# TensorE's sum of state 4 in front of the turns of state 9's products

## The chip, the core and the metric

The kernel runs on one core of a Trainium2 chip. Five engines work side by side, each through its own instruction list in order, and meet at semaphores: TensorE (PE in the profile; its weight loads are PEld), VectorE (DVE), ScalarE (ACT), GpSimd (POOL) and SyncE (SP), which here only issues transfers. The metric is device time in microseconds of one execution; lower is better.

## The reference

Two selective-scan layers (Mamba) run over the rows and over the columns of a 4x128x32x32 input, their outputs are added to the input, and a block of two normalised 3x3 convolutions follows. The loop that matters is the scan. For each of 16 states n of a channel:

```python
def step(h, inp):
    dt_t, B_t, C_t, x_t = inp
    dA = jnp.exp(dt_t[:, :, None] * A)
    h = dA * h + (dt_t * x_t)[:, :, None] * B_t[:, None, :]
    return (h, jnp.einsum('bdn,bn->bd', h, C_t))
...
y = jnp.transpose(ys, (1, 0, 2)) + xc * D_skip
y = y * jax.nn.silu(z)
return jnp.einsum('ble,de->bld', y, W_out)
```

So per state there is a decay exp(dt*A), an input u*B with u = dt*x, a scan h = decay*h + input along time, a product with C, and a sum over the 16 states.

## The kernel before

**Items and states.** The tokens are cut into chunks of 512, and each chunk is done for both layers: 16 items (`ITEMS`), k = 0 to 15, with 16 states each. A state is a tile of 128 partitions x 1024 (two halves of 256 inner channels, 512 tokens). States are numbered through, n = 16k + s; below, "scan 9" is state s = 9 of the item at hand. The loop `for k in range(ITEMS - 1)`, which every engine has in its own form, runs 15 items; item 15 has code of its own. While item k is scanned, the projections of item k + 1 are prepared (convolution taps, z, dt, B, C).

**What a state takes.** The decay is an exponential on ACT (L743, L754). The input comes in one of two ways. For seven "plain" states POOL multiplies u by a B row spread over all partitions (`times_b`, L646; states 4 and 5, and 10 and 11, in one instruction of 2048). For the nine "turned" states (1, 3, 6, 7, 8, 9, 12, 14, 15) ACT makes token-major products (L774), and PE transposes them into a pair of PSUM banks (`turn_input`, L1245, eight transposes; "turn 9" below). DVE scans (L1024). The product with C is POOL's for eleven states (`times_c`, L657, mostly in pairs: 0 and 1, 2 and 3, 4 and 5, 9 and 10, 11 and 12) and DVE's for states 6, 7, 8, 14 and 15 (L1034). PE adds the state into y with matmuls against an identity (`sum_states`, L1252; "sum 4" is that of state 4).

**What orders it.** Every engine's order is written out by hand. Three resources tie them:

- There are two pairs of PSUM banks for scans, used by turns (n modulo 2). Turn 9 writes the pair that state 7 used, so it waits until DVE has read state 7's scan out of it (`wait_pair_free`, `output_dve`); turn 12 waits for scan 10.
- There are ten slots for state tiles. Whoever fills state n's slot waits until PE has summed state n - 10 (`wait_slot_free`, `summed`). For state 0 of item k + 1 that is state 6 of item k.
- A sum waits for the product with C (`wait_output`); sums 4 and 5 wait for the same POOL instruction.

POOL's list for one item is: product of u and B for states 4 and 5 (L646), C for the pairs up to state 5 (three L657), inputs 10 and 11, input 13, then u of the next item (`make_u`, L668) and a small memset (L670), the input of state 0 of the next item (`times_b(n + NST)`, L646), C for 9 and 10, 11 and 12, 13, and the input of state 2.

PE's list around the change, in words: sums 2 and 3; the dt projection of the next item (`project_dt`, L1306); turn 9; sum 4; the transposes of B (`turn_b`, L1318); sums 5 to 8; turn 12; pieces of the output projection (from item 4 on, L1356); the transposes of u in two steps (`turn_u`, L1333), the second of which waits for ACT's copy of the first; turn 14; sum 9; two projections; turn 15.

Of the kernel before, what the change touches and what calls it, by code (L numbers as in the profile page):

```python
# [92 lines left out]
def before_turned(n):  # L93
    m = min(n, LAST - NST)
    return before(TURNED, m) + sum(s < n - m for s in LAST_TURNED)
# [36 lines left out]
def mamba_conv_kernel(nc, t, out):  # L132
# [3 lines left out]
    with ctx:  # L136
# [176 lines left out]
        def wait(eng, semaphore, count):  # L313

            if count > 0:
                eng.wait_ge(semaphore, count)

        def wait_output(eng, n):

            if by_pool(n):  # L320
                wait(eng, output_pool, pool_outputs(n + 1))
            else:
                wait(eng, output_dve, dve_outputs(n + 1))

        def wait_pair_free(eng, n):

            last = n - PAIRS
            if last < 0:
                return
            if by_pool(last):  # L330
                wait(eng, scanned, last + 1)
            else:
                wait(eng, output_dve, dve_outputs(last + 1))
# [23 lines left out]
        def tile(n):  # L357
            return state[:, n % SLOTS, :, :]
# [108 lines left out]
        def copied(g):  # L467

            mine = [q for q in range(g + 1) if (q in BY_ACT) == (g in BY_ACT)]
            return (setup_act if g in BY_ACT else setup_dve), len(mine)  # L470
# [702 lines left out]
        def _(pe):  # L1173
# [3 lines left out]
            def transposes(g):  # L1177

                what, which, sources, cols, _, _ = GROUPS[g]
                there = [q for q in range(g) if meet(q, g)]  # L1180
                if there:
                    pe.wait_ge(*copied(there[-1]))
                if what == "x":
                    pe.wait_ge(load_x[X_PIECE[which]], 16)
                if what == "tap":
                    pe.wait_ge(taps_ready, HALVES * which + target_half(g) + 1)
                if what == "z":
                    pe.wait_ge(load_taps[which], TAP_LOADS)
                if what == "small":
                    pe.wait_ge(load_small[which], SMALL_LOADS)  # L1190
                if what == "out":
                    pe.wait_ge(load_out[which], OUT_LOADS)
                for j, src in enumerate(sources):
                    rows = src.shape[0]
                    mm = pe.transpose(setup_bank(g)[0:src.shape[1], cols * j:cols * j + rows], src,
                                      ident[0:rows, 0:rows])
                mm.then_inc(setup_mm, 1)
# [38 lines left out]
            def turn_input(n):  # L1236

                if n >= LAST:
                    return
                j = before_turned(n)  # L1240
                wait(pe, product_ready, BLOCKS * (j + 1))
                wait_pair_free(pe, n)
                for blk in range(BLOCKS):
                    for h in range(HALVES):
                        mm = pe.transpose(pair[n % PAIRS][:, h, 128 * blk:128 * blk + 128],  # L1245
                                          product[j % PRODUCTS][:, blk, 128 * h:128 * h + 128], ident[:, :])
                mm.then_inc(turned_input, 1)

            def sum_quarter(b, h, weights, source, first, last):

                rows = slice(64 * b, 64 * b + 64)
                return pe.matmul(y_sum[64 * h:64 * h + 64, b, :], weights[rows, :], source[rows, h, :],  # L1252
                                 start=first, stop=last)

            def sum_states(n):

                if n < 0:
                    return
                k, m = n // NST, n // NST % 2
                if n % NST == 0:  # L1260
                    wait(pe, gated, HALVES * k)
                    wait(pe, xc_ready, 2 * k + 2)
                    if k == 0:
                        pe.wait_ge(*copied(NG - 1))
                    if k < 2:
                        pe.wait_ge(diag_ready, HALVES * (m + 1))
                    for b, h in QUARTERS:
                        sum_quarter(b, h, d_diag[m][:, h, :], xc[m], True, False)
                wait_output(pe, n)
                for b, h in QUARTERS:  # L1270
                    mm = sum_quarter(b, h, ident2[:, :], tile(n), False, n % NST == NST - 1)
                mm.then_inc(summed, 1)

            def project_z(k, h):

                if k > 0:
                    wait(pe, xc_ready, 2 * k + h + 1)
                pe.matmul(by_sequence(z_place(k)[h]), w_z[k % 2][:, h, :], chunk_of(k, LPAD)).then_inc(z_mm, 1)  # L1278
# [17 lines left out]
            def project_dt(k):  # L1296

                wait(pe, dbc_ready, k + 1)
                if k == 0:
                    pe.wait_ge(*copied(6))  # L1300
                for h in range(HALVES):
                    for a in range(2):
                        if h == 0 and a == 1:
                            wait(pe, gate_ready, 2 * k + 2)
                        rows = slice(64 * a + BC, 64 * a + XROWS)
                        mm = pe.matmul(work[a][:, THALF * h:THALF * (h + 1)], w_dt[k % 2][rows, 128 * h:128 * h + 128],  # L1306
                                       dbc[rows, :])
                        if h == HALVES - 1:
                            mm.then_inc(dt_mm, 1)
# [50 lines left out]
            def output_piece(k, i):  # L1360

                if k < ITEMS_PER_IMAGE:
                    return
                if i == 0 and k < ITEMS - 1:
                    wait(pe, b_tok_ready, k + 2)
                mm = project_out(k // ITEMS_PER_IMAGE - 1, 2 * (k % ITEMS_PER_IMAGE) + i,
                                 work[0][:, 128 * i:128 * i + 128])
                if i == 1:
                    mm.then_inc(out_mm, 1)
# [48 lines left out]
            for k in range(ITEMS - 1):  # L1418
                n = NST * k
                if k == 0:  # L1420
                    for g in GROUPS_INSIDE[0]:
                        transposes(g)
                    for part in range(KCONV):
                        project(1, part)
                    for g in GROUPS_INSIDE[1]:
                        transposes(g)
                    turn_input(3)
                    for g in GROUPS_INSIDE[2]:
                        transposes(g)
                    for part in range(KCONV, HALVES * KCONV):  # L1430
                        project(1, part)
                else:
                    turn_input(n + 3)
                    project(k + 1, 2)
                    project(k + 1, 3)
                    project(k + 1, 7)
                sum_states(n)
                turn_input(n + 6)
                project_z(k + 1, 0)
                sum_states(n + 1)  # L1440
                turn_input(n + 7)
                project_dbc(k + 1)
                project_z(k + 1, 1)
                turn_input(n + 8)
                sum_states(n + 2)
                sum_states(n + 3)
                project_dt(k + 1)
                turn_input(n + 9)
                sum_states(n + 4)
                turn_b(k + 1)  # L1450
                sum_states(n + 5)
                sum_states(n + 6)
                sum_states(n + 7)
                sum_states(n + 8)
                turn_input(n + 12)
                output_piece(k, 0)
                turn_u(k + 1, 0)
                output_piece(k, 1)
                turn_u(k + 1, 1)
                turn_input(n + 14)  # L1460
                sum_states(n + 9)
                project(k + 2, 4)
                project(k + 2, 5)
                turn_input(n + 15)
                sum_states(n + 10)
                sum_states(n + 11)
                sum_states(n + 12)
                sum_states(n + 13)
                turn_input(n + NST + 1)
                sum_states(n + 14)  # L1470
                sum_states(n + 15)
                project(k + 2, 0)
                project(k + 2, 1)
                project(k + 2, 6)
            for s in range(NST):
                n = LAST - NST
# [85 lines left out]
```

## Time and profile before

| | |
|---|---|
| three timed runs | 829.07 us median (828.79 to 829.14) |
| profiled execution | 827.01 us, of which span 825.2 us |
| PE busy | 742.3 us (90%) |
| DVE busy | 730.6 us (89%) |
| ACT busy | 726.1 us (88%) |
| POOL busy | 693.2 us (84%) |
| mean granted TensorE clock | 0.969 |

The 15 items of the loop fill the span from about 47 to 700 us. A timeline row is one instruction, or a run of equal ones (x8), with its start, its duration, and in brackets the idle time before it and the instruction that released it. A table by windows gives the busy time of each engine in a stretch; the granted clock there is a share of 2.4 GHz, so that 0.50 is the 1.2 GHz level.

### The profile page before, as it was taken

To read this page: it belongs to the slowest core of one execution; us is meant where nothing else is said; L and a number is where in the kernel's file an instruction comes from. 1 tells how busy PE (TensorE), PEld (TensorE's weight loads), DVE (VectorE), ACT (ScalarE), POOL (GpSimd) and SP (SyncE) were. 2 spreads that over 40 slices of the span, in tenths; PEclk is the share of its full clock that TensorE was granted. 3 is DMA by queue.
4 is the path that set the end of the run, shared out by engine and by line. 5 is a ranking of instruction groups with operands and counts; after the bars stand their busy time and mean duration, and the time that the engine had idled before them with its cause. 6 is when DMAs were issued, how large, how long until landed. Compare 5 with 4: busy or idle time off the path is not lost.

```text
span 825.2 us, 13613 instructions
## 1 busy us (share of the span) xinstructions
PE 742.3 (90%) x4790; PEld 397.9 (48%) x4790; DVE 730.6 (89%) x472; ACT 726.1 (88%) x1358; POOL 693.2 (84%) x227
## 2 busy tenths in 40 slices
PE   8698889898989999989898998989999897799998
PEld 5443444443444444445444444443535444457876
DVE  4899999999999999999999999999999999795141
ACT  5999999999999999999999999999999999665050
POOL 0579999999999999999999999999999999870000
PEclk9899999999999999999999999999999999799999
DMA  7716061626253424535160616352534334000011
GB/s 205 297 49 242 29 234 47 220 100 219 78 195 102 188 111 136 186 97 200 58 232 25 231 53 218 103 214 83 194 103 166 132 122 164 1 1 1 1 39 64
DMA packets 40172, 106.04 MB, mean 128 GB/s; under 512 B 8012, under 2 KB 11176, under 8 KB 40104
## 3 DMA queue, kind: packets, MB, share of 16 engines
q1 hardware_dynamic: 38476, 104.87, 36.4%
q8 instruction: 38, 0.62, 0.3%
q10 hardware_dynamic: 1628, 0.30, 0.2%
q14 instruction: 30, 0.25, 0.1%
HBM read 102.01 MB, written 3.15 MB: 127 GB/s over the span
## 4 chain that ended last, share of the span: by engine, by line
PE 26%; DVE 23%; issue 20%; ACT 18%; POOL 12%; DMA 1%; DVEq 0%; POOLq 0%; ACTq 0%; SPq 0%
DVE state L1024 12%; PE bank L1252 8%; POOL state L657 8%; PE bank L1532 8%; DVE bank L1024 6%; ACT product L774 6%; ACT state L754 5%; PE bank L1245 4%; PE bank L1231 3%; ACT bank L743 3%; POOL state L646 3%; DVE state L1034 2%; DVE x_tok L1045 1%; DVE k_room L1045 1%; POOL u L668 1%
## 5 line engine op out<-in xcount | busy, mean ns | idle before, releaser
L657 POOL TENSOR_TENSOR state<-state,wide 128x2048 f32<-128x2048 f32 (+1 forms) x104 | 407.0, 3946 | 13.9 <-DVE state L1024 13.9
L1252 PE MATMUL bank<-state,ident 64*64 64x512 f32 x2048 | 264.1, 626 | 16.3 <-POOL state L657 16.3
L646 POOL TENSOR_TENSOR state<-u,wide 128x1024 f32<-128x1024 f32 (+1 forms) x77 | 248.6, 3250 | 6.6 <-PE bank L1252 4.3
L774 ACT ACTIVATE product<-u_tok,b_tok 128x256 f32<-128x256 f32 x588 | 246.7, 500 | 2.0 <-PE bank L1245 1.8
L1024 DVE TENSOR_TENSOR_SCAN state<-bank,state 128x1024 f32<-128x1024 f32 x108 | 242.9, 2272 | 0.9 <-ACT bank L743 0.8
L754 ACT ACTIVATE state<-dt,a_neg 128x512 f32<-128x512 f32 x294 | 192.9, 711 | 5.1 <-PE bank L1252 5.1
L1245 PEld LDWEIGHTS bank<-ident,product 128*128 128x128 f32 x1176 | 133.8, 144 | 115.0 <-issue 61.3
L1245 PE MATMUL bank<-ident,product 128*128 128x128 f32 x1176 | 160.9, 281 | 31.5 <-DVE state L1034 19.9
L1024 DVE TENSOR_TENSOR_SCAN bank<-state,bank 128x1024 f32<-128x1024 f32 x76 | 171.8, 2278 | 5.2 <-PE bank L1245 5.2
L1024 DVE TENSOR_TENSOR_SCAN state<-state,bank 128x1024 f32<-128x1024 f32 x71 | 161.2, 2273 | 14.7 <-PE bank L1245 12.6
L743 ACT ACTIVATE bank<-dt,a_neg 128x512 f32<-128x512 f32 x218 | 140.9, 678 | 9.7 <-DVE state L1024 8.5
L1252 PEld LDWEIGHTS bank<-state,ident 64*64 64x64 f32 x2048 | 67.0, 136 | 131.7 <-issue 79.8
L1231 PE MATMUL bank<-x_t,w_tap 128*128 128x512 f32 x256 | 121.2, 606 | 0.2 <-DVE w_tap L526 0.2
L1034 DVE TENSOR_TENSOR state<-bank,wide 128x1024 f32<-128x1024 f32 x77 | 92.4, 1217 | 3.6
L1231 PEld LDWEIGHTS bank<-x_t,w_tap 128*128 128x128 f32 x256 | 45.0, 190 | 63.6 <-issue 63.6
L1532 PE MATMUL bank<-wide 128*128 128x512 f32 (+1 forms) x288 | 67.4, 395 | 2.4 <-ACT wide L925 1.3
L1532 PEld LDWEIGHTS bank<-wide 128*128 128x128 f32 x288 | 54.1, 189 | 15.7 <-issue 1.7
L668 POOL TENSOR_TENSOR u<-dt,xc 128x1024 f32<-128x1024 f32 x15 | 35.5, 2365 | 2.5 <-POOL state L646 2.5
L1278 PE MATMUL bank<-x_t,w_z 128*128 128x512 f32 x64 | 34.2, 617 | 0.0
L1333 PE MATMUL bank<-ident,u 128*128 128x128 f32 x128 | 20.4, 286 | 9.6 <-ACT u_tok L708 9.6
L1252 PE MATMUL bank<-xc,d_diag 64*64 64x512 f32 x128 | 18.3, 644 | 10.4 <-DVE k_room L1045 5.8
L789 ACT ACTIVATE xc<-bank,vectors 128x512 f32<-128x512 f32 x32 | 21.7, 679 | 0.9 <-PE bank L1231 0.7
(102 smaller groups left out, 456.8 us busy)
## 6 DMA issues: line engine op xcount, KB each, us to landing
wide<-bc_rows SPq DMA_DIRECT2D x159, 512.0 KB, 6.5
wide<-bc_rows SPq DMA_DIRECT2D x47, 256.0 KB, 3.8
x_t<-in_x_dram SPq DMA_DIRECT2D x4, 512.0 KB, 6.8
out_dram<-x_t SPq DMA_DIRECT2D x8, 256.0 KB, 2.0
k_room<-in_L_conv_w_dram SPq DMA_DIRECT2D x2, 576.0 KB, 6.1
bc_rows<-dbc SPq DMA_DIRECT2D x32, 32.0 KB, 1.6
state<-in_L_conv_W_in_dram SPq DMA_DIRECT2D x2, 256.0 KB, 3.8
x_tok<-in_x_dram ACTq DMA_DIRECT2D x1, 256.0 KB, 3.7
```

Of the source, the lines that this page charges most:

```text
L646: pool.tensor_tensor(tiles(group), u_for(len(group)), rows(b_wide, PLAIN.index(s), len(group)), ALU.mult).then_inc(plain_input, 1)
L657: pool.tensor_tensor(tiles(group), tiles(group), rows(c_wide, group[0] % NST, len(group)), ALU.mult).then_inc(output_pool, 1)
L668: pool.tensor_tensor(u[:, :, :], dt[m][:, :, :], xc[m][:, :, :], ALU.mult).then_inc(u_ready, 1)
L743: act.activation(pair[n % PAIRS][:, h, :], dt[k % 2][:, h, :], ACT.Exp, scale=a_neg[k % 2][:, h, s:s + 1]).then_inc(plain_decay, 1)
L754: act.activation(tile(n)[:, h, :], dt[k % 2][:, h, :], ACT.Exp, scale=a_neg[k % 2][:, h, s:s + 1]).then_inc(turned_decay, 1)
L774: act.activation(product[j % PRODUCTS][:, blk, :], u_tok[:, blk, :], ACT.Identity, scale=b_tok[k % 2][:, blk, s:s + 1]).then_inc(product_r ...
L1024: dve.tensor_tensor_scan(flat(target), flat(decay), flat(source), 0.0, ALU.mult, ALU.add).then_inc(scanned, 1)
L1034: dve.tensor_tensor(tile(n), pair[n % PAIRS], over_halves(c_wide[:, s, :]), ALU.mult).then_inc(output_dve, 1)
L1231: mm = pe.matmul(by_sequence(work[h]), w_tap[k % 2][:, h, tap, :], chunk_of(k, tap), start=(tap == 0), stop=(tap == KCONV - 1))
L1245: mm = pe.transpose(pair[n % PAIRS][:, h, 128 * blk:128 * blk + 128], product[j % PRODUCTS][:, blk, 128 * h:128 * h + 128], ident[:, :])
L1252: return pe.matmul(y_sum[64 * h:64 * h + 64, b, :], weights[rows, :], source[rows, h, :], start=first, stop=last)
L1532: mm = pe.matmul(by_row(bank[n])[:, dst, :], k_exact[layer][:, q, :], shifted(part, q)[:, src, 0:W], start=(q == TAP_ORDER[0] and part == ...
```

## The change

One call in TensorE's list moves up by one place, for each of the 15 items:

```diff
@@ -1445,8 +1445,8 @@
                 sum_states(n + 2)
                 sum_states(n + 3)
                 project_dt(k + 1)
+                sum_states(n + 4)
                 turn_input(n + 9)
-                sum_states(n + 4)
                 turn_b(k + 1)
                 sum_states(n + 5)
                 sum_states(n + 6)
```

TensorE's list at the first of these places, in item 0 (L1306 is the dt projection, L1245 with `product` the turns, L1252 with `state` the sums, L1318 the transposes of B):

```order
 L1252 MATMUL bank<-state,ident 64x512 x8
 L1306 MATMUL bank<-dbc,w_dt 128x256 x4
-L1245 MATMUL bank<-ident,product 128x128 x8
-L1252 MATMUL bank<-state,ident 64x512 x4
+L1252 MATMUL bank<-state,ident 64x512 x4
+L1245 MATMUL bank<-ident,product 128x128 x8
 L1318 MATMUL bank<-ident,dbc 128x32 x4
 L1252 MATMUL bank<-state,ident 64x512 x16
```

The sum of state 4 now stands between the dt projection and turn 9; the sums of states 5 to 8 (x16) stay behind the transposes of B.

The same place on TensorE in item 7, with the semaphores that each instruction waits for, before:

```order
L1306 MATMUL bank<-dbc,w_dt 128x256 [waits gate_ready]
L1306 MATMUL bank<-dbc,w_dt 128x256 x2
L1245 MATMUL bank<-ident,product 128x128 [waits output_dve,product_ready]
L1245 MATMUL bank<-ident,product 128x128 x7
L1252 MATMUL bank<-state,ident 64x512 [waits output_pool]
L1252 MATMUL bank<-state,ident 64x512 x3
L1318 MATMUL bank<-ident,dbc 128x32 [waits dt_ready]
```

and now:

```order
L1306 MATMUL bank<-dbc,w_dt 128x256 [waits gate_ready]
L1306 MATMUL bank<-dbc,w_dt 128x256 x2
L1252 MATMUL bank<-state,ident 64x512 [waits output_pool]
L1252 MATMUL bank<-state,ident 64x512 x3
L1245 MATMUL bank<-ident,product 128x128 [waits output_dve,product_ready]
L1245 MATMUL bank<-ident,product 128x128 x7
L1318 MATMUL bank<-ident,dbc 128x32 [waits dt_ready]
```

The wait for POOL's product (`output_pool`) has changed places with the wait for DVE's (`output_dve`). The lists of VectorE, ScalarE, GpSimd and SyncE are the same as before.

## Rows read from the trace of the kernel before

**Rows 1.** Waits, whole span: engine, line, releaser; us in total, times, longest.

```profile
PE bank L1245 <- DVE state L1034: 19.9, 15, 1.3
...
POOL state L646 <- PE bank L1252: 4.3, 10, 0.5
```

**Rows 2.** Windows: stretch, length, busy us (instructions) by engine, clock, DMA share, GB/s.

```profile
308.50:352.10 43.60, 39.43 (x276) 19.75 (x276) 42.49 (x25) 42.95 (x82) 43.37 (x14) 1.00 0.46 153
...
396.10:440.20 44.10, 40.80 (x272) 20.36 (x272) 42.56 (x25) 43.14 (x82) 43.32 (x14) 0.96 0.39 139
```

**Rows 3.** POOL timeline, quick item: start, us, instruction [idle before <- releaser].

```profile
281.32 2.36 POOL L668 TENSOR_TENSOR u<-dt,xc 128x1024 f32<-128x1024 f32 x1 [0.17 <-POOL state L646]
283.74 0.15 POOL L670 MEMSET dt<- 128x32 f32 x1
283.86 2.37 POOL L646 TENSOR_TENSOR state<-u,wide 128x1024 f32<-128x1024 f32 x1
...
324.89 2.37 POOL L668 TENSOR_TENSOR u<-dt,xc 128x1024 f32<-128x1024 f32 x1 [0.17 <-POOL state L646]
```

**Rows 4.** POOL timeline, slow item.

```profile
412.45 2.37 POOL L668 TENSOR_TENSOR u<-dt,xc 128x1024 f32<-128x1024 f32 x1 [0.17 <-POOL state L646]
414.88 0.15 POOL L670 MEMSET dt<- 128x32 f32 x1
415.58 2.36 POOL L646 TENSOR_TENSOR state<-u,wide 128x1024 f32<-128x1024 f32 x1 [0.55 <-PE bank L1252]
...
456.62 2.36 POOL L668 TENSOR_TENSOR u<-dt,xc 128x1024 f32<-128x1024 f32 x1 [0.17 <-POOL state L646]
```

**Rows 5.** PE timeline, slow item, and sums 5 to 8 of another slow item.

```profile
407.07 1.13 PE L1306 MATMUL bank<-dbc,w_dt 8*128 8x256 f32 x8
409.55 1.83 PE L1245 MATMUL bank<-ident,product 128*128 128x128 f32 x8 [1.34 <-DVE state L1034]
411.31 1.95 PE L1252 MATMUL bank<-state,ident 64*64 64x512 f32 x8
...
413.43 3.66 PE L1252 MATMUL bank<-state,ident 64*64 64x512 f32 x32
...
588.94 4.45 PE L1252 MATMUL bank<-state,ident 64*64 64x512 f32 x32
```

**Rows 6.** PE timeline, quick item: turn 9, sum 4, second half of turn_u.

```profile
321.95 1.06 PE L1245 MATMUL bank<-ident,product 128*128 128x128 f32 x8 [1.34 <-DVE state L1034]
322.95 1.09 PE L1252 MATMUL bank<-state,ident 64*64 64x512 f32 x8
...
331.86 0.66 PE L1333 MATMUL bank<-ident,u 128*128 128x128 f32 x4 [0.65 <-ACT u_tok L708]
```

**Rows 7.** Windows, turn 9 to turn_b in the slow item of rows 5.

```profile
409.50:413.40 3.90, 3.85 (x20) 1.97 (x20) 2.94 (x2) 3.87 (x6) 3.73 (x3) 0.56 1.01 282
```

**Rows 8.** DVE timeline: scans 9 and 15, quick; scans 4 and 5; scan 9, slow.

```profile
323.12 2.29 DVE L1024 TENSOR_TENSOR_SCAN state<-state,bank 128x1024 f32<-128x1024 f32 x1 [0.19 <-PE bank L1245]
...
338.36 2.30 DVE L1024 TENSOR_TENSOR_SCAN bank<-state,bank 128x1024 f32<-128x1024 f32 x1 [0.71 <-PE bank L1245]
...
351.92 4.46 DVE L1024 TENSOR_TENSOR_SCAN state<-bank,state 128x1024 f32<-128x1024 f32 x2
...
367.59 2.29 DVE L1024 TENSOR_TENSOR_SCAN state<-state,bank 128x1024 f32<-128x1024 f32 x1 [1.07 <-PE bank L1245]
```

**Rows 9.** POOL timeline: C for states 0 to 5; C for 4 and 5.

```profile
347.92 13.55 POOL L657 TENSOR_TENSOR state<-state,wide 128x2048 f32<-128x2048 f32 x3
...
400.93 4.56 POOL L657 TENSOR_TENSOR state<-state,wide 128x2048 f32<-128x2048 f32 x1
```

**Rows 10.** PE timeline: turn 9 and turn_u of item 0, a gap of item 15.

```profile
59.46 1.06 PE L1245 MATMUL bank<-ident,product 128*128 128x128 f32 x8 [1.11 <-DVE state L1034]
...
69.68 0.66 PE L1333 MATMUL bank<-ident,u 128*128 128x128 f32 x4 [2.84 <-ACT u_tok L708]
...
705.04 1.94 PE L1245 MATMUL bank<-ident,product 128*128 128x128 f32 x8 [4.68 <-DVE state L1024]
```

## The prediction

> **What bounds the kernel now.** I read the page's busy shares first (the table above): four engines are between 84% and 90% busy, so no share names the bound, and the stage has to be looked at. The stage is the main loop: 15 items of about 44 us, each the same list of work on every engine. The table of busy time by item comes next. It has two kinds of items [rows 2]. An item like the one from 308.50 lasts 43.6 us at a granted clock of 1.00; one like that from 396.10 lasts 44.1 us at a mean of 0.96, so a part of it ran at the 1.2 GHz level. GpSimd is busy 43.37 us of the first and 43.32 us of the second: its work does not grow, the other half microsecond is waiting.
>
> So GpSimd (POOL) is followed through one item of each kind. From one u (L668) to the next, POOL in the quick item takes 324.89 - 281.32 = 43.57 us [rows 3], and the only idle time noted is 0.17 us in front of u itself, which waits for POOL's own last product (three of the other quick items read the same). In the slow item it is 456.62 - 412.45 = 44.17 us [rows 4]: the same instructions, plus 0.55 us of waiting in front of the input product that follows u and the small memset. That product is state 0's of the next item; its slot is free only when TensorE has summed state 6, and the releaser named is TensorE's L1252. Over the whole span this wait occurs 10 times for 4.3 us [rows 1]. **POOL is the bound of every item, and this wait is the only thing that lengthens it.** VectorE (DVE) comes close behind: in a quick item it idles 0.19 us before scan 9 and 0.71 us before scan 15 [rows 8], so its own work is about 43.57 - 0.90 = 42.67 us an item.
>
> Why is sum 6 late in the slow items? TensorE (PE) ends the dt projection at 407.07 + 1.13 = 408.20, then idles 1.34 us until VectorE's output of state 7 frees the bank that turn 9 writes [rows 5]. This gap is there in all 15 items, 19.9 us in total [rows 1]. Behind it, the clock falls: 0.56 granted on average from 409.50 to 413.40 [rows 7]. Turn 9 takes 1.83 us, the sum of state 4 1.95 us [rows 5]; in a quick item, after the same gap of 1.34 us, they take 1.06 and 1.09 us [rows 6]. Sums 5 to 8 then begin at 413.43, four in 3.66 us, so sum 6 is done at about 415.3 and POOL, free since 414.88 + 0.15 = 415.03, goes on at 415.58. In five of the ten the low stretch lies mostly on the sums instead (they take up to 4.45 us [rows 5], turn 9 at most 1.32 us); POOL's wait is of the same size there.
>
> **The change, part by part.** It adds and removes nothing: per item one sum (eight records of 64x512) goes in front of eight transposes. DVE, ACT, POOL and SP keep their order, and neither step issues a DMA.
>
> *Sum 4 in front of turn 9.* Sum 4 needs POOL's product of the pair 4 and 5, which began at 400.93 and took 4.56 us: ready at 405.49 [rows 9], 2.7 us before PE gets there at 408.20. So it starts at once and ends at 408.20 + 1.09 = 409.29. Turn 9 cannot start before 409.55 in either order, because it waits for DVE. The sum costs nothing on the path: the gap covers it with 0.25 us to spare. Without that cover (a gap under 1.09 us) the difference would push turn 9. The narrowest of the 15 is that of item 0, 1.11 us [rows 10].
>
> *Turn 9, with the gap nearly filled.* The operation is not shown in this place without the long gap, so it is bounded: 1.06 us (quick row) to 1.83 us (slow row). I take 1.06, because the gap shrinks from 1.34 to about 0.25 us and PE works through the stretch that precedes it. The rest of the wait for turn 9 (0.19 us at least on DVE [rows 8]) stays. Its weights are the products; whether their load is hidden behind sum 4 or not is at most a tenth or two of a microsecond on a DVE that has 0.9 us to spare.
>
> *Sums 5 and 6.* After turn 9 (409.55 + 1.06 = 410.6) come turn_b, a few tenths, and two sums of 3.66 / 4 = 0.92 us: sum 6 ends at about 412.8, 2.2 us before POOL asks at 415.03. With turn 9 still at 1.83 us it is about 413.6, still 1.4 us early. The wait of POOL therefore goes in all ten items at either clock; this is why I trust the sign.
>
> *What is late next.* Nothing on POOL: the quick items show what POOL meets with no wait for sum 6. Their closest follower is scan 5, which ends at 351.92 + 4.46 = 356.38; POOL's third product of three from 347.92 (13.55 us, 4.52 each) starts at 356.96 [rows 8, 9]. 0.5 us are spare there. In a quick item PE will now be a sum ahead after turn 9, but turn 12 waits for scan 10 of DVE, so it starts where it did and the second gap of about 0.9 us opens there. For quick items the edit is worth nothing.
>
> *The sum.* Ten waits of 4.3 us together, and 0.03 us each because without a wait the product starts 0.03 us before the memset's recorded end (283.86 against 283.74 + 0.15) [rows 3]: 4.3 + 0.3 = 4.6 us. Against the profiled execution: span 825.2 - 4.6 = 820.6, time 827.01 - 4.6 = 822.4. The median of the timed runs, 829.07, lies 2.06 us above the profiled execution; I take the saving off it: **824.5 us**. How many of the 15 items wait in a timed run is not shown. With all 15 at 0.46 us it would be 6.9 us, giving 822.2; with eight, 3.7 us, giving 825.4. The last item, which is not edited, has a low stretch of its own behind a gap of 4.68 us [rows 10]; moved by 4.6 us it may end earlier or later, which I put at up to 1 us either way, an estimate from turn 9's 0.8 us between the clocks.
>
> **The rivals.** *The low clock stays behind turn 9.* For it: the clock fell after a gap of 1.34 us in ten items and not in the other five, so the gap alone doesn't settle it. Of this the Trainium skill (TensorE: Matmul & The Clock Gate, section "Why this matters for your kernels") asks only to avoid idle gaps clearly longer than this one; by that rule the fall would have another cause, and filling the gap would leave it. The trace speaks for neither clearly: one gap of 2.84 us in item 0 [rows 10] has no slow instruction behind it. The time: POOL's wait still goes (above), but scan 9 still waits up to 1.07 us [rows 8], and DVE's 42.67 + 1.07 = 43.74 us is then 0.17 us above POOL's 43.57. In the five items where the low stretch covers turn 9 that is under 0.9 us: 824.5 + 0.9 = 825.4 at most.
>
> *The low clock moves on, and the edit ends slower.* PE's idle time is not removed, it goes to the gap before turn 12, in front of the wait for the copy of u (0.65 us in a quick item, 2.84 in item 0 [rows 6, 10]). If the clock fell there, the slow stretch would lie on sum 9, the projections and turn 15, for which scan 15 already waits. A low stretch loses (1.83 - 1.06) + (1.95 - 1.09) = 1.63 us [rows 5, 6]; 0.5 us are spare before POOL, so 1.1 us an item. The longer waits for u are in the first four items, which have no output pieces to fill them: four of them give back 4.4 us, 828.9, no change. From five items on it is slower; all 15 would be 829.07 + 16.5 - 4.6 = 841. Against it: the quick items have 0.65 us there, item 0 has 2.84 us, and they stay at full clock, and nothing precedes turn 12 but four dense sums.
>
> *Sum 4 holds up turn 9.* PE works in order: in the slow item sum 4 was ready at 405.49 and stood behind turn 9 until 411.31 [rows 5, 9]. The other way round, turn 9 waits for whatever sum 4 waits for. That costs from the point where POOL's pair lands after 409.55 - 1.09 = 408.46, 3.0 us later than now; each microsecond beyond is one on DVE. POOL would have to fall 3 us behind DVE, and the edit moves POOL forward.
>
> *The edit does nothing* is excluded: it stands in the instruction lists of all 15 items.
>
> **How the numbers follow.** Forecast 0.73 (824.5, itself from 822.3 to 826). Low clock stays: 0.10 (824.9 to 825.4). Low clock moves on in one to three items: 0.07 (825.6 to 827.8); in four, or the wait of POOL returns in another form: 0.05 (about 828.9); in five or more: 0.03. Sum 4 late: 0.02. About 0.2%, 1.7 us, is what a measurement of this kernel can tell from no change; so faster (under 827.4) has 0.73 + 0.10 + 0.05 = 0.88, same 0.02 + 0.05 = 0.07, and slower 0.05. The range goes from the case of 15 waiting items, 822.2, to 827.2, which leaves out about 1 in 8.
>
> **What would show it.** Right: no wait of POOL for L1252 before L646; items of 43.6 us throughout; PE's gap before turn 9 0.2 to 0.4 us; a new gap before turn 12; clock 1.00 in most items. Wrong: POOL idle before L657 with scan 5 as its releaser, a granted clock of 0.96 that returns with slow turns 14 and 15, or PE waiting for POOL in front of sum 4.

## The result

| | timed runs | profiled execution | its span | granted clock |
|---|---|---|---|---|
| before | 829.14 us median (828.79 to 830.79, five runs) | 827.01 us | 825.2 us | 0.969 |
| after | 826.40 us median (825.15 to 827.18, five runs) | 825.15 us | 823.4 us | 0.979 |

The ratio is 0.996, with a 95% interval of 0.9945 to 0.9974; by the medians the kernel after is 2.7 us, or 0.3%, faster. 824.5 us had been predicted.

The waits over the whole span of the kernel after (engine, line, releaser; us in total, times, longest):

```profile
PE bank L1333 <- ACT u_tok L708: 19.3, 15, 2.9
...
POOL state L657 <- DVE state L1024: 15.0, 12, 3.9
...
PE bank L1245 <- DVE state L1034: 5.3, 17, 0.3
...
POOL state L646 <- DVE state L992: 2.8, 1, 2.8
```

The wait of POOL at L646 for TensorE's sum, ten times in [rows 1], is in no row any more; what is left at that line is a single wait for VectorE's L992. TensorE's 19.9 us in front of turn 9 [rows 1] have become 4.5 us, 14 waits of 0.32 us each (the other three of the 17 belong to another turn). Its timeline in item 1 (start, us, instruction, idle before and releaser):

```profile
101.28 1.13 PE L1306 MATMUL bank<-dbc,w_dt 8*128 8x256 f32 x8
102.35 1.09 PE L1252 MATMUL bank<-state,ident 64*64 64x512 f32 x8
103.76 1.06 PE L1245 MATMUL bank<-ident,product 128*128 128x128 f32 x8 [0.32 <-DVE state L1034]
105.00 3.66 PE L1252 MATMUL bank<-state,ident 64*64 64x512 f32 x32
109.54 1.07 PE L1245 MATMUL bank<-ident,product 128*128 128x128 f32 x8 [0.88 <-DVE state L1024]
```

Sum 4 starts as the dt projection ends, turn 9 follows at full clock 0.32 us after it, and the four sums 5 to 8 come at full clock too (3.66 us); the new gap, 0.88 us, is in front of turn 12. (Here it waits for VectorE's scan; in twelve later items the releaser named is ACT's product, L774.) POOL at the place of [rows 4], here in item 2, now has no wait:

```profile
150.49 2.36 POOL L668 TENSOR_TENSOR u<-dt,xc 128x1024 f32<-128x1024 f32 x1 [0.17 <-POOL state L646]
152.91 0.15 POOL L670 MEMSET dt<- 128x32 f32 x1
153.03 2.37 POOL L646 TENSOR_TENSOR state<-u,wide 128x1024 f32<-128x1024 f32 x1
...
182.96 4.56 POOL L657 TENSOR_TENSOR state<-state,wide 128x2048 f32<-128x2048 f32 x1 [0.39 <-DVE state L1024]
...
194.50 2.38 POOL L668 TENSOR_TENSOR u<-dt,xc 128x1024 f32<-128x1024 f32 x1 [0.17 <-POOL state L646]
```

But the same period has a wait that the kernel before did not have, 0.39 us for scan 5. It belongs to the second of two kinds of items that are still there. Windows in the manner of [rows 2], the first two lines from early items, the third from a later one:

```profile
132.50:176.00 43.50, 38.40 (x256) 18.29 (x255) 41.86 (x24) 42.48 (x81) 43.24 (x14) 0.96 0.45 153
...
176.00:219.60 43.60, 38.31 (x256) 18.15 (x255) 41.71 (x23) 42.44 (x81) 42.98 (x14) 0.96 0.43 141
...
350.40:394.00 43.60, 39.49 (x273) 19.73 (x272) 42.49 (x25) 42.95 (x82) 43.37 (x14) 1.00 0.42 141
```

**A measure that leaves the set-up out.** From the first u (L668) to the fifteenth, 14 periods (the period of item k runs from the u made in it to the one made in item k + 1), no work of the set-up or of the last item is counted; below this is "the loop". Before, it took 614.54 us; after, 611.25, that is 3.3 us less; 14 periods of 43.57 [rows 3] would be 610.0. What lies ahead of the first u is not touched by the edit, but for the edited place in item 0, and yet it differs from execution to execution:

```profile
61.93 2.37 POOL L668 TENSOR_TENSOR u<-dt,xc 128x1024 f32<-128x1024 f32 x1 [0.17 <-POOL state L646]
```

```profile
63.23 2.37 POOL L668 TENSOR_TENSOR u<-dt,xc 128x1024 f32<-128x1024 f32 x1 [0.17 <-POOL state L646]
```

The first line is of before, the second of after: 1.3 us. Over all the profiles below it starts between 61.9 and 64.9 us. That is why the two profiled executions differ by 1.9 us only and the loops by 3.3. The profile of before has the shortest set-up of all; how much of the 2 us by which it is below its own median comes from that is not shown.

### The profile page after: what moved, and what is told of

The parts are those of the page before. It is cut to its first block, busy times and chain, and to the rows that moved or that the text cites. A ratio compares the mean times of both kernels' runs of the same rounds, so it can differ in the third digit from the quotient of the medians.

```text
span 823.4 us, 13613 instructions
## 1 busy us (share of the span) xinstructions
PE 733.0 (89%) x4790; PEld 395.9 (48%) x4790; DVE 730.2 (89%) x472; ACT 724.9 (88%) x1358; POOL 693.4 (84%) x227
## 4 chain that ended last, share of the span: by engine, by line
ACT 31%; PE 22%; POOL 18%; issue 17%; DVE 10%; DMA 1%; ACTq 1%; POOLq 0%; DVEq 0%
ACT product L774 11%; POOL state L657 10%; PE bank L1532 8%; ACT state L754 7%; POOL state L646 6%; PE bank L1252 5%; ACT bank L743 5%; DVE state L1024 5%; PE bank L1245 3%; PE bank L1231 3%; DVE bank L1024 2%; POOL u L668 2%; ACT dt L804 1%; ACT gate L781 1%; ACT L861 1%
## 5 line engine op out<-in xcount | busy, mean ns | idle before, releaser
L1252 PE MATMUL bank<-state,ident 64*64 64x512 f32 x2048 | 255.0, 608 | 14.7 <-POOL state L657 14.6
L646 POOL TENSOR_TENSOR state<-u,wide 128x1024 f32<-128x1024 f32 (+1 forms) x77 | 248.7, 3250 | 3.2 <-DVE state L992 2.8
L774 ACT ACTIVATE product<-u_tok,b_tok 128x256 f32<-128x256 f32 x588 | 246.7, 500 | 2.0 <-PE bank L1245 1.9
L1245 PEld LDWEIGHTS bank<-ident,product 128*128 128x128 f32 x1176 | 132.7, 142 | 120.7 <-ACT product L774 64.9
L1245 PE MATMUL bank<-ident,product 128*128 128x128 f32 x1176 | 158.3, 279 | 29.7 <-DVE state L1024 12.7
L1252 PEld LDWEIGHTS bank<-state,ident 64*64 64x64 f32 x2048 | 66.3, 133 | 128.4 <-issue 81.2
L668 POOL TENSOR_TENSOR u<-dt,xc 128x1024 f32<-128x1024 f32 x15 | 35.5, 2364 | 2.5 <-POOL state L646 2.5
L1252 PE MATMUL bank<-xc,d_diag 64*64 64x512 f32 x128 | 18.3, 644 | 10.8 <-DVE k_room L1045 5.8
L1333 PEld LDWEIGHTS bank<-ident,u 128*128 128x128 f32 x128 | 15.1, 147 | 22.3 <-ACT u_tok L708 22.3
```

The source lines that it names most:

```text
L646: pool.tensor_tensor(tiles(group), u_for(len(group)), rows(b_wide, PLAIN.index(s), len(group)), ALU.mult).then_inc(plain_input, 1)
L668: pool.tensor_tensor(u[:, :, :], dt[m][:, :, :], xc[m][:, :, :], ALU.mult).then_inc(u_ready, 1)
L774: act.activation(product[j % PRODUCTS][:, blk, :], u_tok[:, blk, :], ACT.Identity, scale=b_tok[k % 2][:, blk, s:s + 1]).then_inc(product_r ...
```

## The experiments

| kernel | timed median (range) | ratio to before, 95% | loop, us | periods over 43.7 us | low stretches in the loop |
|---|---|---|---|---|---|
| before | 829.14 (828.79 to 830.79) | | 614.54 | 10 | 10, behind turn 9's gap |
| after | 826.40 (825.15 to 827.18) | 0.9945 to 0.9974 | 611.25 | 2 | 3, behind the wait for u |
| one slot more, order of before | 825.46 (824.78 to 826.44) | 0.9951 to 0.9975 | 610.20 | 0 | 7, behind turn 9's gap |
| gap filled, order of before | 825.69 (824.38 to 826.76) | 0.9951 to 0.9977 | 611.41 | 3 | 3, behind the wait for u |
| after, wait for u filled | 823.18 (822.89 to 823.87) | 0.9923 to 0.9947 | 610.01 | 0 | 0 |
| sums 4 and 5 in front | 824.96 (824.27 to 827.45) | 0.9947 to 0.9973 | 611.90 | 3 | 3, behind the wait for u |
| change from item 4 on | 825.00 (824.59 to 825.90) | 0.9941 to 0.9965 | 612.11 | 4 | 4, behind turn 9's gap |
| after, once more | 825.56 (823.80 to 827.40) | 0.9944 to 0.9972 | 610.93 | 2 | 3, behind the wait for u |
| before, wait for u filled | 828.09 (827.10 to 829.84) | 0.9982 to 1.0001 | 614.19 | 9 | 10, behind turn 9's gap |
| after, filled, one slot more | 823.72 (823.47 to 823.91) | 0.9923 to 0.9948 | 610.22 | 0 | 0 |
| after, filled, last gap half filled | 824.04 (822.95 to 825.13) | 0.9923 to 0.9961 | 610.02 | 0 | 0 |

Before ran on each chip beside them: 828.69 us for runs three to six of the table, 829.05 for the next four, 829.03 for the last. Loops and low stretches are of the profiled execution; a low stretch is one in which the granted clock is at the 1.2 GHz level. What a kernel gains on the median of before and what it gains in the loop differ by up to 1.1 us one way (one slot more: 3.2 and 4.3 us) and 1.6 us the other (change from item 4 on: 4.1 and 2.4 us). Set-up and last item, which the loop leaves out, vary by such amounts; which of them it is, one profile of each kernel does not tell. So the loop shows what a mechanism is worth, and differences of up to 1.6 us between two medians are not explained here.

**My theory** was that only POOL's wait for sum 6 lengthens an item and that the edit ends sum 6 early enough to remove it. **The rivals**: the low clock, not POOL's wait, is what costs; or the edit moves the low clock elsewhere and gives part of the gain back.

**One slot more, nothing else.** The order is that of before, so that TensorE's list and its gap stay as they are, and only the reason for POOL's wait is taken away:

```diff
-SLOTS = 10
+SLOTS = 11
```

> The order of before, with eleven slots for state tiles instead of ten: GpSimd's input of state 0 then waits for the sum of state 5 instead of state 6, some 0.9 us earlier, while TensorE's gap of 1.34 us before turn 9 and the low clock behind it stay. Theory A (GpSimd's wait for sum 6 is the whole of it): that wait, 10 times for 4.3 us, is gone; from the first u to the last (614.5 us before, 611.3 us after) it takes 610 to 611.5 us, and the median is 3 to 4.5 us under before. Theory B (the slow instructions themselves cost, by VectorE waiting for turn 9 and turn 12): the low stretches stay in some ten items and the time stays within 1 us of before.

Measured: 0.9963 of before, 3.2 us less; loop 610.20 us, 4.3 us less, all 14 periods between 43.56 and 43.63. The clock still falls, seven times in the loop. TensorE in one of its slow items:

```profile
367.01 1.06 PE L1245 MATMUL bank<-ident,product 128*128 128x128 f32 x8 [1.34 <-DVE state L1034]
368.00 1.81 PE L1252 MATMUL bank<-state,ident 64*64 64x512 f32 x8
...
370.09 4.41 PE L1252 MATMUL bank<-state,ident 64*64 64x512 f32 x32
```

and POOL at the same time:

```profile
369.85 2.36 POOL L668 TENSOR_TENSOR u<-dt,xc 128x1024 f32<-128x1024 f32 x1 [0.17 <-POOL state L646]
372.26 0.15 POOL L670 MEMSET dt<- 128x32 f32 x1
372.38 2.37 POOL L646 TENSOR_TENSOR state<-u,wide 128x1024 f32<-128x1024 f32 x1
```

Gap and slow sums stand as in [rows 5], and POOL goes on at once. So the low clock by itself, at this place, costs the loop nothing; it acts only through the slot of state 6, and in the loop that wait was worth the 4.3 us of [rows 1].

**The gap filled, order of before.** TensorE adds a sum with weights of zero (of the same eight records) in front of turn 9; sum 4 stays behind it (cut: the zero tile and the body of `add_nothing`):

```diff
                 project_dt(k + 1)
+                add_nothing(k)
                 turn_input(n + 9)
                 sum_states(n + 4)
```

> The order of before, but the gap before turn 9 is filled by four matmuls with zero weights that add nothing to y (as long as one sum, 1.09 us); sum 4 stays behind turn 9. It is extra work that leaves the result as it is. Theory A with the clock as the cause of sum 6 being late: the clock no longer falls behind turn 9, sum 6 ends where it does in a quick item of before, GpSimd's wait is gone, and the time is within 1 us of after (826.4). Theory C (it is the order, sum 4 done a microsecond earlier): the waits of 0.3 to 0.5 us stay in most items and the time stays within 1 us of before (829.1).

Measured: 0.9964, loop 611.41, within 0.2 us of after. TensorE in a later item (L1255 with `zero` is the added sum, L1248 the turn, the third row sum 4, the last sums 5 to 8):

```profile
408.41 1.09 PE L1255 MATMUL bank<-xc,zero 64*64 64x512 f32 x8
409.82 1.06 PE L1248 MATMUL bank<-ident,product 128*128 128x128 f32 x8 [0.32 <-DVE state L1037]
410.81 1.09 PE L1255 MATMUL bank<-state,ident 64*64 64x512 f32 x8
...
412.07 3.66 PE L1255 MATMUL bank<-state,ident 64*64 64x512 f32 x32
```

Sum 6 has as much work in front of it as before, and one dummy more in the gap, and yet POOL no longer waits for it. Sum 6, the second of the last row, ends at about 413.9 here, 1.4 us before POOL asks for its slot at 415.19 + 0.15 = 415.34. So the clock that stays up is enough, without the new order: what the change needs is that something stands in the gap. Whether the new order would be enough at the low clock, as the prediction reckoned, no run shows, since with the gap filled the clock never fell there. The kernel also has after's loss in items 1 to 3, although there is no gap in front of turn 12 here:

```profile
109.23 1.09 PE L1248 MATMUL bank<-ident,product 128*128 128x128 f32 x8
...
113.42 0.66 PE L1343 MATMUL bank<-ident,u 128*128 128x128 f32 x4 [2.67 <-ACT u_tok L711]
113.92 1.76 PE L1248 MATMUL bank<-ident,product 128*128 128x128 f32 x8
```

The first row is turn 12 without idle time, the third turn 14 at the low level. So the gap before turn 12 is not needed for the loss; what is left is the wait of 2.67 us for the copy of u.

**The wait for u filled, in the order of after.** In items 0 to 3, which have no output pieces, TensorE makes eight products with the identity into the bank of those pieces, which nobody reads then:

```diff
             def output_piece(k, i):
 
-                if k < ITEMS_PER_IMAGE:
-                    return
                 if i == 0 and k < ITEMS - 1:
                     wait(pe, b_tok_ready, k + 2)
+                if k < ITEMS_PER_IMAGE:
+                    for q in range(4):
+                        pe.matmul(work[0][:, 128 * i:128 * i + 128], ident[:, :], w_out[q // 2][:, q % 2, :],
+                                  start=(q == 0), stop=(q == 3), skip_group_check=True)
+                    return
```

> After, and in items 0 to 3 eight matmuls with the identity stand where the later items have their output pieces, into a bank that nothing reads; extra work, the result is as it was. Theory A (what after does not gain is the low clock that now falls behind the wait for the copy of u in the early items, with scan 15 late and GpSimd waiting for scan 5): the gap of 2.6 to 2.75 us shrinks to about 0.75, the clock stays at 1.00 in items 1 to 3, GpSimd's waits of 0.39 and 0.41 us go, and from the first u to the last it takes 610 to 610.5 us; the median is 0.7 to 1.2 us under after's 826.4. Rival (the rest is something else): the same as after, 826.4, first u to last 611.3.

Measured: 0.9935 of before, 823.18 us; loop 610.01, all periods 43.53 to 43.60. It is faster than both kernels. Its median is 3.2 and 2.4 us under those of the two measurements of after, where 0.7 to 1.2 us had been expected; the loop shows 1.2 and 0.9 us, and where the rest lies, single profiles don't tell. TensorE in item 1, as in the fence above, here with half of the added products in the first row:

```profile
110.94 1.06 PE L1366 MATMUL bank<-w_out,ident 128*128 128x128 f32 x8
...
114.30 0.66 PE L1333 MATMUL bank<-ident,u 128*128 128x128 f32 x4 [0.97 <-ACT u_tok L708]
114.79 1.04 PE L1245 MATMUL bank<-ident,product 128*128 128x128 f32 x8
...
116.75 1.09 PE L1252 MATMUL bank<-state,ident 64*64 64x512 f32 x8 [0.93 <-POOL state L657]
```

The wait is 0.97 us, turn 14 and sum 9 are quick, and sum 9 waits 0.93 us for POOL's product. Turn 14 and sum 9 of after, in the same item, and then the rows of its item 3, with VectorE and POOL behind them:

```profile
114.29 1.90 PE L1245 MATMUL bank<-ident,product 128*128 128x128 f32 x8
116.29 1.76 PE L1252 MATMUL bank<-state,ident 64*64 64x512 f32 x8
...
201.94 0.66 PE L1333 MATMUL bank<-ident,u 128*128 128x128 f32 x4 [2.62 <-ACT u_tok L708]
202.44 1.33 PE L1245 MATMUL bank<-ident,product 128*128 128x128 f32 x8
203.96 1.99 PE L1252 MATMUL bank<-state,ident 64*64 64x512 f32 x8 [0.20 <-POOL state L657]
205.88 2.26 PE L1231 MATMUL bank<-x_t,w_tap 128*128 128x512 f32 x4
```

```profile
209.11 2.30 DVE L1024 TENSOR_TENSOR_SCAN bank<-state,bank 128x1024 f32<-128x1024 f32 x1 [1.38 <-PE bank L1245]
```

```profile
227.11 4.56 POOL L657 TENSOR_TENSOR state<-state,wide 128x2048 f32<-128x2048 f32 x1 [0.41 <-DVE state L1024]
...
238.66 2.36 POOL L668 TENSOR_TENSOR u<-dt,xc 128x1024 f32<-128x1024 f32 x1 [0.17 <-POOL state L646]
```

The last three fences are the chain of the loss in item 3: wait for u, low level, late turn 15, scan 15 waits 1.38 us where [rows 8] have 0.71, scan 5 of the next item is late, POOL waits 0.41 us. The period is 238.66 - 194.50 = 44.16 us, the one before it 194.50 - 150.49 = 44.01. Together they are 1.03 us over two periods of 43.57, most of the 1.24 us by which after's loop is longer than that of this kernel.

**Sum 5 in front as well.** As after, with `sum_states(n + 5)` also moved in front of turn 9, to see how far VectorE's spare time carries.

> After, and sum 5 too stands in front of turn 9 in the 15 items. Two sums, 1.95 us, are more than the gap of 1.34 us: turn 9 starts some 0.6 us later and scan 9 waits 0.8 instead of 0.19 us. Theory A (GpSimd is the bound and VectorE has 0.7 us to spare before scan 15): from the first u to the last 611 to 612 us, median within 1 us of after's 826.4. Rival (VectorE is the bound): 0.6 us in each of 15 items, 9 us more than after, 835.

Measured: 0.996, the same as after, with a median 1.4 and 0.6 us under its two measurements; loop 611.90. In a later item TensorE has no gap in front of turn 9; the third row is turn 12, which now waits 1.74 us for ACT's product:

```profile
408.01 1.95 PE L1252 MATMUL bank<-state,ident 64*64 64x512 f32 x16
409.88 1.09 PE L1245 MATMUL bank<-ident,product 128*128 128x128 f32 x8
...
415.70 1.07 PE L1245 MATMUL bank<-ident,product 128*128 128x128 f32 x8 [1.74 <-ACT product L774]
```

```profile
411.08 2.29 DVE L1024 TENSOR_TENSOR_SCAN state<-state,bank 128x1024 f32<-128x1024 f32 x1 [0.69 <-PE bank L1245]
```

Turn 9 now waits for the two sums, scan 9 begins 0.5 us later (0.69 against 0.19 us of waiting), and the periods of the later items are 43.56 to 43.61 all the same: what VectorE loses at scan 9 it has to spare. Only in items 1 to 3, where scan 15 is late too, the two add up (43.98, 44.26 and 44.31 us).

**The change from item 4 on only.** Items 0 to 3 keep the order of before, to see whether their old course avoids the new loss.

```diff
-                sum_states(n + 4)
+                if k >= ITEMS_PER_IMAGE:
+                    sum_states(n + 4)
                 turn_input(n + 9)
+                if k < ITEMS_PER_IMAGE:
+                    sum_states(n + 4)
```

> After's order in items 4 to 14 only; items 0 to 3 keep the order of before. Theory A: in items 4 to 14 GpSimd has no wait and an item takes 43.6 us; in items 1 to 3 the low clock is back behind turn 9 where it falls at all, GpSimd waits up to 0.4 us for sum 6 in each, and the low clock behind the wait for the copy of u is gone or rarer. From the first u to the last 610 to 611.3 us; the median lies between that of the kernel with the filled wait (823.2) and that of after (826.4). Rival (the early items cost the same either way): as after.

Measured: 825.00 us, 0.9953; loop 612.11, more than expected. In the four items without the change the old wait is back, once per item:

```profile
POOL state L646 <- PE bank L1252: 2.0, 4, 1.0
```

In the profiled execution the clock fell in item 0 too, and there the wait was 1.0 us, longer than any in [rows 1]. The medians do not tell whether a fall behind turn 9's gap or one behind the wait for u is the dearer one: after, measured once more on the same chip beside it, had 825.56 us. The periods do, for items 1 to 3, where each kernel has a fall in every item: they add up to 131.83 us here and to 131.82 us in after, so the two cost the same there; the longer loop comes from item 0 (44.57 us).

> After, unchanged, for the comparison on one chip with the other kernels of this call, and for a second profiled execution of it. Theory A: items of 43.6 us but for items 0 to 3, in which the low clock falls in some and GpSimd waits for scan 5 there; 825 to 827 us. If the profile shows another set of slow items or a set-up of another length than the first one (first u at 63.2 us), that accounts for the spread of after's times (825.2 to 827.2).

Its loop, 610.93 us with periods of 44.02 and 44.11 in items 2 and 3, repeats the first measurement (611.25). Its six runs lie between 823.80 and 827.40 us, wider than those of any other edited kernel. All eleven runs of after have a median of 825.81 us, 3.2 to 3.3 below before's 829.05 and 829.14 beside them: what the loops say.

**The wait for u filled, in the order of before**, with the same eight products as above.

> The order of before, with the extra matmuls of the filled wait in items 0 to 3 alone. Theory A (they help only because the change moves the idle time there): GpSimd's waits for sum 6 stay, the median is within 1 us of before. Rival (the extra matmuls help by themselves, by keeping the clock up elsewhere too): 2 us or more under before, as they were 3.2 us under after.

Measured: 0.9992, not to be told from no change. The waits of POOL are those of [rows 1]:

```profile
POOL state L646 <- PE bank L1252: 4.3, 10, 0.6
```

So the filling is worth nothing that can be told from zero by itself: before had no fall behind the wait for u. It gains only what the change would otherwise lose.

**Both reasons removed at once**: after, wait for u filled, and eleven slots.

> The kernel with the filled wait (after's order, extra matmuls in items 0 to 3) and eleven slots too. Theory A (GpSimd is busy without a break in all items, so no earlier sum can help): first u to last 609.9 to 610.3 us, median within 0.7 us of 823.2. Rival (some wait for a slot is left): under 822.5.

Measured: 823.72 us, loop 610.22, nothing further. There is no wait left in the loop for the extra slot to remove; 14 periods of POOL's own 43.57 us are the floor.

**The gap of the last item.** As after with the wait for u filled, with 16 products with the identity in the wait of 4.68 us of [rows 10].

> As e3_filled_u_wait, and in the last item TensorE also multiplies 16 times by the identity, into a bank that nobody reads any more, in its longest wait (4.68 us for state 15's scan), so that its clock may stay up there. In e3 the clock is low for 10 us of the last item, and from then on TensorE's sums and turns stand in the chain that ends last (a turn 1.94 us instead of 1.06, sums 1.99 instead of 1.09). If that stretch costs time, the time is 1 to 2.3 us under e3's 823.2 us, and the part from the last u to the end is 146.0 to 147.5 us instead of 148.3. If the other engines set the end there, both stay: 823.2 and 148.3.

Measured: 824.04 us (822.95 to 825.13), no gain, loop 610.02. From the last u to the end it was 149.3 us instead of 148.3, which neither side had expected. By TensorE's list the wait is that of turn 6 of the last item, for the scan of state 4, and not for state 15's scan. TensorE there, from the added products on, and a scan behind it:

```profile
696.68 3.74 PE L1489 MATMUL bank<-w_out,ident 128*128 128x128 f32 x32
701.48 1.06 PE L1245 MATMUL bank<-ident,product 128*128 128x128 f32 x8 [1.06 <-DVE state L1024]
705.39 1.99 PE L1252 MATMUL bank<-xc,d_diag 64*64 64x512 f32 x8 [2.85 <-DVE k_room L1045]
...
709.01 1.97 PE L1245 MATMUL bank<-ident,product 128*128 128x128 f32 x8
```

```profile
711.09 4.46 DVE L1024 TENSOR_TENSOR_SCAN state<-state,bank 128x1024 f32<-128x1024 f32 x2 [2.43 <-PE bank L1245]
```

The same turn and scan without the added products:

```profile
709.84 1.09 PE L1245 MATMUL bank<-ident,product 128*128 128x128 f32 x8
```

```profile
711.04 4.46 DVE L1024 TENSOR_TENSOR_SCAN state<-state,bank 128x1024 f32<-128x1024 f32 x2 [1.55 <-PE bank L1245]
```

Turn 6 is quick now, 1.06 us instead of 1.94, but VectorE was not waiting for it: its scan follows without idle time in both kernels. The sums of the last item still wait for VectorE's k_room, 2.85 us, and the low stretch has moved behind that second wait, onto turn 7. That takes 1.97 us instead of 1.09, and the scan behind it waits 2.43 us instead of 1.55: 0.9 of the 1.0 us that were lost. Since only one of the two waits was filled, what the last item would take with the clock up throughout stays open.

## Why the prediction was right, and where it was 2 us off

**What bounds the kernel: right.** One slot more removes POOL's wait, leaves the order as it is and seven of the low stretches in place, and all the periods become 43.56 to 43.63 us. POOL is the bound, and its wait for sum 6 was the only thing that lengthened a period of the kernel before.

**Sum 4 free, turn 9 at 1.06 us: right.** Sum 4 starts at 102.35, as the projection ends, with no wait for POOL in front; the gap is 0.32 us, where 0.2 to 0.4 had been named; turn 9 takes 1.06 us, never 1.83. The rival in which the low clock stays behind turn 9 has fallen. (In what the prediction says of the gap before, one of the five items in which the clock stayed up, item 0, has 1.11 us and not 1.34.) The rule of the Trainium skill that was weighed against this (TensorE: Matmul & The Clock Gate, section "Why this matters for your kernels") asks only to avoid idle gaps clearly longer than 1.34 us. No longer gap was taken away from this place, and yet the ten falls behind it went, both with the real sum and with the sum of zeros: here the measurement decides against what I had drawn from the rule, a fall with another cause.

**Sum 6 early enough in all items: right.** There is no wait for it in any of them.

**What is late next: the step that failed.** "Nothing on POOL" was read off the quick items, of which before has only one with the long wait for u: item 0, where the clock stayed up behind 2.84 us [rows 10], which I took as evidence against a fall. In items 1 to 3 of before TensorE came to that place late, because its sums were slow: the wait was 1.65, 1.39 and 1.01 us. With quick sums it comes early, the wait is 2.75, 2.63 and 2.62 us, and the clock falls behind it. The rival "the low clock moves on, in one to three items" had this mechanism and its place, in the items without output pieces, and got a chance of 0.07. It was the case. Its price was too high: 1.1 us an item had been worked out by charging the whole loss of a low stretch (1.63 us) less the 0.5 us to spare. Measured are 0.1, 0.4 and 0.6 us in items 1, 2 and 3. The low stretch does lie wholly in front of turn 15, but its share on turn 14 (1.90 us instead of 1.04 in item 1) costs next to nothing, because sum 9 behind it waits for POOL's product anyway, 0.93 us in the kernel with the wait filled. What counts lies on sum 9 and the projections behind it: from u to scan 15 it takes 14.10, 14.47 and 14.61 us in items 1 to 3 of after and 13.44 with the wait filled, so 0.7, 1.0 and 1.2 us more. Of each of them 0.6 us goes into what was spare. So the 1.63 us was the wrong term; the 0.5 us to spare was nearly right. The 825.6 to 827.8 us given for this rival hold the measured 826.4. That the stated range holds it too is in part luck: three falls at the price given would have made 827.8 us, beyond its end at 827.2.

**The sum.** Predicted 4.6 us; the ten waits themselves were worth 4.3 (one slot more) to 4.5 (the loop of before less 610.0). Given back: 611.25 - 610.01 = 1.2 us. Left: 3.3 us in the loops, and about as much in the medians of all runs. From 829.07 that would be 825.8; the five runs of the result gave 826.4, and the six of the second measurement 825.56. So the other 0.6 us is within the scatter of after's runs, which is 3.6 us wide.

**The last item** was given up to 1 us either way: from the last u to the end it takes 148.87 us, before 148.75.

## What to carry to other kernels

When one engine bounds every period, look up which of its waits differ between a quick and a slow period, and price exactly that wait; a buffer more for what it waits for tests it, without touching the engine that is waited for. Where a stall of an engine is filled, its next stalls can come earlier and grow, as the wait for u did here: read off how long each would be at the new pace in every kind of item, and don't take one item that went well as proof for the others. When a late engine is priced, look for a wait on its way that takes up a part of the lateness. Filling gaps pays in pairs here: the first fill alone gave back 1.2 of its 4.5 us, the other alone gained nothing that could be told from zero, both together reached the bound.

## What was not expected of the hardware

The granted clock does not follow from the last gap alone. Behind the same 1.34 us in front of turn 9 it fell in ten items of before and not in four others; behind 2.84 and 2.94 us in item 0 it stayed at 1.00 (before and after), behind 2.62 to 2.75 us in items 1 to 3 of after it fell. Behind the same wait for u of 2.53 us in item 3 it fell with the gap filled and stayed at 1.00 with one slot more. Which executions and items fall was not settled: with the order of before in item 0, the clock stayed up there in two profiles (before, one slot more) and fell in another (the change from item 4 on).

The set-up varies too, in code that no kernel here changes but for a small memset with the gap filled. The first u starts between 61.93 and 64.85 us; ahead of it the clock was at the low level for 6.8 us in all in the two shortest set-ups (61.93 and 61.98) and for 13.6 us in the longest, but for 13.6 us also in one that ends at 62.86, so that is not all of it. A comparison of two single profiles of this kernel is blurred by up to 3 us; the distance from the first u to the last came out 0.3 us apart in the two profiles of after (611.25 and 610.93).
